# First maxima of an attention kernel: two pairs of maximum matmuls, then two pieces of the early work

### What does this kernel compute?

```python
Q, K = _rope(Q, K)                      # projections with bias, rotated
K = jnp.repeat(K, G, axis=1)            # G = 4 query heads for each key head
V = jnp.repeat(V, G, axis=1)
scores = jnp.einsum('bhqd,bhkd->bhqk', Q, K) / np.sqrt(HD).astype(np.float32)
w = jax.nn.softmax(scores, axis=-1)     # needs the maximum of each query's row
attn = jnp.einsum('bhqk,bhkd->bhqd', w, V)
```

### What does the change do?

In each of the seven quarters both maximum pairs are now issued one behind the other, and the quarter's two pieces of early work behind them. Before, the order was pair, piece, pair, piece. The transposition of group 0's maxima stays behind the first piece of the fifth quarter.

```diff
                     if (n, i) == (0, 1):
                         pe.wait_ge(first_k_in, 2)
                     max_scores(0, n, i)
+                for i in range(PAIRS):
                     second_batch(PAIRS * n + i)
             pe.wait_ge(qk_in[1], 32 * HALVES)
             for n in range(AHEAD):
                 for i in range(PAIRS):
                     max_scores(1, n, i)
+                for i in range(PAIRS):
                     second_batch(PAIRS * (TB + n) + i)
                     if (n, i) == (0, 0):
                         pe.wait_ge(neg_done, 1)
```

### What did one profiled run look like?

The page is one execution under the profiler, slowest core; times in us unless marked ns, Lnnn a source line. Parts: engine busy times, 40 slices in busy tenths (PEclk is TensorE's granted clock), DMA queues, the critical chain, the costliest instruction groups (busy, mean ns, idle before and its releaser), DMA issues.

```text
span 304.7 us, 4732 instructions
## 1 busy us (share of the span) xinstructions
PE 288.2 (95%) x1703; PEld 150.5 (49%) x1703; DVE 213.8 (70%) x340; ACT 167.6 (55%) x330; POOL 105.2 (35%) x120
## 2 busy tenths in 40 slices
PE   7999999999999999899999999999999989999990
PEld 3543323334333343233333333343466889999980
DVE  7678879997989999889899999716876033222321
ACT  1134347888788887787787788777415111112100
POOL 6229700658267999301001001003034522223331
PEclk9999999999999999999999999999999999999996
DMA  6933630257985847757427624429106195001100
GB/s 203 321 74 101 203 95 24 71 129 258 322 248 165 253 128 236 207 157 241 161 95 209 196 66 147 158 55 347 34 2 210 54 277 194 27 31 37 34 29 29
DMA packets 29184, 44.39 MB, mean 146 GB/s; under 512 B 5541, under 2 KB 19141, under 8 KB 29034
## 3 DMA queue, kind: packets, MB, share of 16 engines
q1 hardware_dynamic: 26602, 36.10, 38.1%
q0 software_dynamic: 2560, 8.01, 8.5%
HBM read 31.52 MB, written 11.94 MB: 143 GB/s over the span
## 4 chain that ended last, share of the span: by engine, by line
PE 79%; DMA 6%; DVE 5%; issue 3%; ACT 3%; POOL 2%; SPq 0%; POOLq 0%; DVEq 0%; ACTq 0%
PE bank L1300 18%; PE bank L1328 18%; PE max_pair L1287 10%; PE bank L1587 8%; PE max_pair L1572 8%; DMA sb_qx<-sb_shift_rows 4%; PE max_pair L1155 4%; PE bank L1186 2%; DVE sb_negmax L903 2%; ACT sb_probs L769 2%; PE max_pair L1349 1%; PE bank L1209 1%; PE bank L1306 1%; DMA routed_scratch<-sb_experts,sb_slot_i 1%; PE bank L1356 1%
## 5 line engine op out<-in xcount | busy, mean ns | idle before, releaser
L903 DVE TENSOR_REDUCE sb_negmax<-max_pair 128x2 f32<-128x1024 f32 x128 | 151.2, 1220 | 16.3 <-PE max_pair L1287 15.7
L769 ACT ACTIVATE sb_probs<-bank 128x512 f32<-128x512 f32 x250 | 130.5, 603 | 26.4 <-PE bank L1300 26.3
L1300 PE MATMUL bank<-sb_qx,sb_kx 64*128 64x512 f32 x250 | 87.2, 465 | 2.5 <-DMA sb_qx<-sb_shift_rows 1.6
L1328 PE MATMUL bank<-sb_probs,sb_vx 128*18 128x512 f32 x512 | 67.4, 598 | 0.6 <-ACT sb_probs L769 0.3
L1300 PEld LDWEIGHTS bank<-sb_qx,sb_kx 64*128 64x128 f32 x250 | 36.2, 184 | 64.2 <-ACT sb_probs L769 55.3
L1287 PE MATMUL max_pair<-sb_kx,sb_qx 62*128 62x512 f32 x256 | 57.7, 432 | 0.6 <-DVE sb_negmax L903 0.4
L586 POOL TENSOR_TENSOR sb_experts<-sb_attn 64x512 f32<-64x512 f32 x6 | 7.7, 1287 | 77.5 <-DMA sb_attn<-rec_scratch 77.4
L1287 PEld LDWEIGHTS max_pair<-sb_kx,sb_qx 62*128 62x128 f32 x256 | 25.7, 185 | 17.0 <-issue 7.8
L811 ACT ACTIVATE sb_late<-max_pair 128x512 f32<-128x512 f32 x16 | 9.6, 597 | 43.5 <-PE max_pair L1572 43.5
L1572 PE MATMUL max_pair<-sb_attn,sb_experts 128*128 128x128 f32 x256 | 29.8, 275 | 0.6 <-DVE sb_attn L1109 0.6
L1572 PEld LDWEIGHTS max_pair<-sb_attn,sb_experts 128*128 128x128 f32 x256 | 29.5, 192 | 1.0 <-issue 0.8
(11 more groups left out here) (194 smaller groups left out, 247.8 us busy)
## 6 DMA issues: line engine op xcount, KB each, us to landing
sb_experts<-w_in SPq DMA_DIRECT2D x16, 1024.0 KB, 5.8
sb_qx<-qx_scratch SPq DMA_DIRECT2D x30, 128.0 KB, 3.6
qx_scratch<-sb_experts POOLq DMA_DIRECT2D x2, 1024.0 KB, 5.0
sb_kx<-kx_scratch SPq DMA_DIRECT2D x30, 64.0 KB, 3.8
qx_scratch<-sb_experts POOLq DMA_DIRECT2D x3, 512.0 KB, 4.5
o_scratch<-sb_o_sbuf SPq DMA_DIRECT2D x6, 256.0 KB, 2.1
routed_scratch<-sb_experts POOLq DMA_DIRECT2D x1, 1040.0 KB, 7.3
sb_probs<-routed_scratch SPq DMA_DIRECT2D x8, 130.0 KB, 2.6
```

Source lines behind the costliest of these rows:

```text
L769: nc.scalar.activation(probs[:, j % 2, i, :], tile_bank[n][:], ACT.Exp, scale=SCALE).then_inc(tile_taken, 1)
L903: nc.vector.tensor_reduce(negmax[:, g % 2, :, i, j], max_pair[n % 2][:], AX_X, ALU.max, negate=True).then_inc(slot_taken, 1)
L1300: nc.tensor.matmul(tile_bank[n][:], kx[rows_h, g % SLOTS, j * P:(j + 1) * P].bitcast(F32R), qx[rows_h, g % SLOTS, i // HALVES, :].bitcast( ...
L1328: last = nc.tensor.matmul(o_bank[32 * i:32 * i + WIDE, :], vx[:, at:at + WIDE], probs[:, j % 2, i, :], start=(j == 0 and g % 2 == 0), stop ...
```

### How fast was the old version?

| | before |
|---|---|
| median of 3 runs | 305.97 us (305.6 to 306.82) |
| profiled execution, own time | 306.42 us |
| its span | 304.7 us |
| PE busy | 288.2 us (95%) |
| DVE busy | 213.8 us (70%) |
| ACT busy | 167.6 us (55%) |
| POOL busy | 105.2 us (35%) |
| mean granted TensorE clock | 0.992 |

### Faster or slower?

New time over old: 0.9955, so close to no change.

| | before | with the change |
|---|---|---|
| median of 20 runs each | 306.95 us | 305.41 us |
| ratio, with its 95% interval | | 0.9955 (0.9939 to 0.9971) |
| span of the profiled execution | 304.7 us | 303.0 us |
| first maximum matmul to first exponential matmul | 21.49 to 42.58: 21.09 us | 21.45 to 41.10: 19.65 us |
| from there to the end of the span | 262.1 us | 261.9 us |

The kernel is faster by 0.45%, some 1.4 us (0.0045 x 306.95; the two medians differ by 1.54 us). The trace puts that into the stage that the change touches: it is 1.44 us shorter, and what follows it is as long as it was to within 0.2 us.

What follows compares the result with a forecast made beforehand. The prediction took PE to bound the stage between 21.5 and 42.6 us. One wait for ACT gave nothing and the other 0.43 us, so 305.97 - 0.43 = 305.5 us, with a range from 304.2 to 306.8.

Steps and rivals of the forecast that it cites:

- The change removes no work: it permutes PE's order.: Between 21.5 and 42.6 us: PE's work is only reordered, with a pair at 0.43 us and a piece at 1.05.
- The rotation comes one pair later, so the two cancel: Before the fourth tile's projection: one more pair fits PE's 0.76 us wait, but the rotation comes 0.43 us later, net zero.
- A second pair fits into the wait, 0.43 us saved: Before the second transposition of V: a second pair fits PE's 0.44 us wait, nothing in front is delayed, saving 0.43 us.
- DVE becomes no limit.: In a round PE needs about 2.96 us and DVE 2.46 us, so a buffer is free before its next pair.
- The later transfer of the shift rows doesn't gate the exponentials.: Transfer, issued at 35.31 us before, moves 0.43 us later; taking 3.58 us, it still lands ahead of 42 us.
- The attention behind them keeps it.: Attention behind the first exponentials, a chain mostly of PE, keeps their 0.43 us earlier start.

### Why was the prediction right in sign and range, and wrong in its reason?

**The main cause.** The change makes PE's own work shorter: between the first maxima and the first exponentials it is busy 18.49 us instead of 19.89, with the same matmuls at full granted clock. The maxima use 62 rows of the array, most early pieces all 128. At each change from one kind to the other PE spends about 0.19 us more, as long as the load of the incoming weights, which begins there only with the new group. In the fourth quarter two pairs of maxima and two pieces of early work went from 2.96 to 2.58 us. A small full-array matmul put between the two pairs cost 0.31 us a quarter more than a 62-row one with as many columns in the same place: it is the full-array matmul, with its two changes of tiling, that costs, and not any break. By the starts of PE's rows with it, two changes at 0.19 us and 0.13 us for the matmul itself make up its cost.

**"The change removes no work: it permutes PE's order."** This is the step that failed. The prediction took 0.43 us for a pair and 1.05 us for a piece as properties of the work, in whatever order. Each holds one change of tiling: four maximum matmuls side by side take 0.67 us, not 0.86, and four projection matmuls 1.91 us, not 2.10. The grouped quarter was mis-sized by 0.38 us.

**"The rotation comes one pair later, so the two cancel" (PE's first wait for ACT, 0.76 us).** Nearly right in size for that quarter by itself, but not by this reason. With only the third and sixth quarters grouped, the rotation (a piece of early work whose result ACT's chain needs) came no later, and still the third quarter shortened by just 0.14 us: its second pair stood 0.79 us for DVE to free the buffer. In the full change the rotation comes only 0.03 us later (3.39 us behind the first maximum matmul instead of 3.36), since the first quarter is 0.33 us shorter. The fourth tile's projection then starts 6.18 us behind that matmul (6.15 before), with one more pair already done: what grouping saved ahead of the wait doesn't move that projection, which still follows ACT's chain.

**"A second pair fits into the wait, 0.43 us saved" (PE's second wait for ACT, 0.44 us).** Nearly right by itself, wrong in the full change. With only the third and sixth quarters grouped, the sixth went from 3.63 to 3.11 us, and 0.34 us of this came from the wait (0.44 to 0.10 us). With all seven grouped, PE comes before DVE has freed the buffer, and the pair waits 0.63 us for DVE; the quarter takes 3.62 us (35.01 to 38.63). PE's time not busy in the whole stage went only from 1.20 to 1.16 us: the waits for ACT became waits for DVE, and of the 0.43 us of waiting that were to be saved 0.04 us were.

**"DVE becomes no limit."** This failed too. The prediction compared PE's 2.96 us a quarter with DVE's 2.46. With 2.58 us on PE the margin is 0.12 us, and a pair behind a wait, or the split of the maxima that DVE does between two groups, uses it up.

**The later transfer of the shift rows doesn't gate the exponentials.** No wait for it appears ahead of the first exponential matmul, which follows the last piece at once. The transposition itself wasn't late at all: it came at 33.88 us, 0.63 us earlier than before, since PE had gained more by then than one more pair in front of it cost.

**"The attention behind them keeps it."** Right: from the first exponential matmul to the end the span has 262.1 us before and 261.9 us after.

So it is luck that the forecast of 305.5 us lies beside the 305.41 us measured: the kernel before measured higher in its 20 runs (306.95 us) than the 305.97 us it was counted from, and the gain, about 1.4 us, is three times the predicted 0.43 us and has another source.

### What carries over to other kernels?

When matmuls that use half of the array's rows alternate with full-array ones, count the changes of kind: one cost about 0.19 us here with weights of 128 columns, and a mean time read from alternating matmuls already holds one. Group them by kind as far as buffers allow, then check which engine is the next limit; here DVE took back what grouping saved in PE's waits. Read PE's busy and idle time over the stage apart: the length alone would have hidden that busy time shrank while waiting only changed its releaser.

### What did the runs show of the hardware that was not expected?

- The fixed part of a group follows the incoming weight load. For the modulation rows, whose weights have 2 columns (a load of 0.09 us), two matmuls took 0.95 us before (38.87 to 39.82) and four take 1.81 us (39.29 to 41.10): 0.09 us once and 0.43 for each. For 128 columns it is 0.19. This is the timeline with the change, PE's rows and one of PEld's:

```profile
38.63 0.73 PE L1287 MATMUL max_pair<-sb_kx,sb_qx 62*128 62x512 f32 x4
39.29 1.88 PE L1209 MATMUL bank<-sb_experts,sb_silu 128*2 128x512 f32 x4
39.72 0.08 PEld L1209 LDWEIGHTS bank<-sb_experts,sb_silu 128*2 128x2 f32 x1 [0.35 <-issue]
41.10 0.50 PE L1300 MATMUL bank<-sb_qx,sb_kx 64*128 64x512 f32 x1
```

- Whether the cost is the load itself or an emptying of the array of about the same length isn't told apart by a run made for it; that it shrinks with the load's columns speaks for the load, without showing it.
- The second quarter, whose two pieces both use 64 rows, gained nothing (1.83 us before, 1.90 after). Its transposition of V runs interleaved with the maxima in both kernels, and with the change its second pair waits for DVE: the four maxima take 0.79 us instead of 0.67.
- The granted clock fell once in the middle of this stage: in the kernel with the small full-array matmul between the pairs it was 0.52 from 28.82 to 32.40 us, with PE busy for 7.79 of the 8.00 us before (20.80 to 28.80). What made it fall isn't known from these runs.
